# V's high part against both parts of the probabilities in one product, and an fp32 row in front of the split

## What was changed

`values` multiplies V's high part with the high and the low part of the probabilities in one matmul of 448 columns, whose halves land side by side in the bank; V's low part with the probabilities' high part adds 224 columns to the first half. So 24 matmuls stand in place of 36. VectorE then adds the bias to the first half into an fp32 row `ao32`, and the second half onto it; ScalarE copies the row to fp16, and VectorE takes the difference. ScalarE's copy, VectorE's difference and the output jobs each come a step later than before. The PSUM bank comes free after VectorE's second addition. To make room the ring of layer 0's queries has four places in place of five.

```diff
 
 
     k3 = [(0, "K", k, (3, 0)), (1, "K", k, (3, 1)), (2, "Q", k, 3)]
-    outs = [(6, "out", k, 0), (7, "out", k, 1)]
+    outs = [(7, "out", k, 0), (8, "out", k, 1)]
     if k >= ITEMS:
         return outs
     x = k + 1
 
 
         kk = sb("kk", [P, KRING, 2, M], F16)
-        q0 = sb("q0", [P, KRING, 2, 2, S], F16)
+        q0 = sb("q0", [P, 4, 2, 2, S], F16)
         vflat = sb("v", [P, 2, 2 * MT * 512], F16)
         v = vflat[:, :, :].rearrange("p y (x m n) -> p y x m n", x=2, m=MT)
         cT = sb("cT", [P, 2 * KT * M], F16)
         ptflat = sb("pt", [P, 2 * 12 * 2 * S], F16)
         pt = ptflat[:, :].rearrange("p (y c b n) -> p y c b n", y=2, c=12, b=2)
         ao_hi, ao_lo = sb("aohi", [P, 8, S], F16), sb("aolo", [P, 8, S], F16)
+        ao32 = sb("ao32", [P, S])
         shared_rows = sb("rows", [P, 8 * D])
         xq = shared_rows[0:ST, 0:2 * D].rearrange("p (t d) -> p t d", t=NT)
         fin = xq
             return 0 if k < L0_ITEMS else (k + 1) % 2
 
         def q_at(k, e):
-            return q0[:, (4 * k + e) % KRING, :, :, :] if k < L0_ITEMS else q1[:, e, :, :, :]
+            return q0[:, e, :, :, :] if k < L0_ITEMS else q1[:, e, :, :, :]
 
         def k_at(k, e):
             return kk[:, (4 * k + e) % KRING, :, :]
 
 
         names = ["job_full", "job_hi", "job_free", "scores_ready", "ttr_done", "exp_done", "r_scaled", "r_done", "p_hi", "p_lo",
-                 "pv_ready", "ao_hi_done", "ao_lo_done", "q_spread", "xq_loaded", "x_stats", "x_mv", "xn_pool",
+                 "pv_ready", "ao_first", "ao_sum", "ao_hi_done", "ao_lo_done", "q_spread", "xq_loaded", "x_stats", "x_mv", "xn_pool",
                  "xn_done", "res_loaded", "res_biased", "bo_loaded", "bo_scaled", "f_stats", "f_mv", "fin_pool", "fin_step", "x_ready",
                  "stored", "parts_stored", "parts_loaded", "mask_loaded", "mask_ready", "piece_hi", "piece_lo",
                  "small", "late_loaded", "scaled", "norm_scaled", "q_zeroed", "hl_zeroed", "experts_loaded"]
                     if 4 * gg == plan.items[k].n0:
                         pe.wait_ge(s["job_free"], plan.index["V", k, MT - 1] + 1)
                     if opens and tile >= 1:
-                        pe.wait_ge(s["ao_lo_done"], tile)
+                        pe.wait_ge(s["ao_sum"], tile)
                     first_head = plan.items[k].unit(4 * gg - plan.items[k].n0)[0]
                     for m in range(MT):
                         n = min(P, M - m * P)
-                        for x, (p_part, v_part) in enumerate(((0, 0), (0, 1), (1, 0))):
+                        for v_part in range(2):
                             for b in range(2):
                                 h = first_head + b
                                 at = h % L.group * L.dh
-                                last = nc.tensor.matmul(ps_pv[at:at + L.dh, 0, 0:S],
-                                                        v[0:n, k % 2, v_part, m, h * L.dh:(h + 1) * L.dh],
-                                                        pt[0:n, gg % 2, p_part * MT + m, b, :],
-                                                        start=(m == 0 and x == 0), stop=(m == MT - 1 and x == 2),
+                                both = pt[0:n, gg % 2, m:m + MT + 1:MT, b, :] if v_part == 0 else pt[0:n, gg % 2, m, b, :]
+                                o = ps_pv[at:at + L.dh, 0, 0:(2 - v_part) * S]
+                                if v_part == 0:
+                                    o = o.rearrange("p (x n) -> p x n", x=2)
+                                last = nc.tensor.matmul(o, v[0:n, k % 2, v_part, m, h * L.dh:(h + 1) * L.dh], both,
+                                                        start=(m == 0 and v_part == 0),
+                                                        stop=(m == MT - 1 and v_part == 1),
                                                         tile_position=(0, at), skip_group_check=True)
                     last.then_inc(s["pv_ready"], 1)
 
 
                 def output_high(tile):
 
-                    act.wait_ge(s["pv_ready"], plan.tile_groups(tile))
-                    x, column = bias_column(tile)
-                    nc.scalar.activation(ao_hi[:, ao_slot(tile), :], ps_pv[:, 0, 0:S], ACT.Identity,
-                                         bias=biases[x]["bv"][:, column:column + 1]).then_inc(s["ao_hi_done"], 1)
+                    act.wait_ge(s["ao_sum"], tile + 1)
+                    nc.scalar.activation(ao_hi[:, ao_slot(tile), :], ao32[:, :], ACT.Copy)\
+                        .then_inc(s["ao_hi_done"], 1)
 
                 for x in range(2):
                     for n in ("bk", "bq", "bv"):
                 for n in range(plan.total):
                     if n < NU:
                         exponential(n)
-                    gg = (n - 3 - PV_LAG) // 4
-                    if n % 4 == (3 + PV_LAG) % 4 and 0 <= gg < NU // 4 and plan.group_tile(gg)[3]:
+                    gg = (n - 4 - PV_LAG) // 4
+                    if n % 4 == (4 + PV_LAG) % 4 and 0 <= gg < NU // 4 and plan.group_tile(gg)[3]:
                         k, e, _, _ = plan.group_tile(gg)
                         output_high(4 * k + e)
                     for r in plan.at[n]:
                                                    scalar=rnorm[:, n % 4:n % 4 + 1], in1=hl[:, n % HL, 0, 0:M],
                                                    op0=ALU.mult, op1=ALU.subtract).then_inc(s["p_lo"], 1)
 
+                def output_sum(tile):
+
+                    dve.wait_ge(s["pv_ready"], plan.tile_groups(tile))
+                    if tile >= 1:
+                        dve.wait_ge(s["ao_lo_done"], tile)
+                    x, column = bias_column(tile)
+                    nc.vector.tensor_scalar(ao32[:, :], ps_pv[:, 0, 0:S], biases[x]["bv"][:, column:column + 1],
+                                            None, ALU.add).then_inc(s["ao_first"], 1)
+                    dve.wait_ge(s["ao_first"], tile + 1)
+                    nc.vector.tensor_tensor(ao32[:, :], ps_pv[:, 0, S:2 * S], ao32[:, :], ALU.add)\
+                      .then_inc(s["ao_sum"], 1)
+
                 def output_low(tile):
 
                     dve.wait_ge(s["ao_hi_done"], tile + 1)
-                    x, column = bias_column(tile)
-                    nc.vector.scalar_tensor_tensor(out=ao_lo[:, ao_slot(tile), :], in0=ps_pv[:, 0, 0:S],
-                                                   scalar=biases[x]["bv"][:, column:column + 1],
-                                                   in1=ao_hi[:, ao_slot(tile), :], op0=ALU.add, op1=ALU.subtract)\
-                      .then_inc(s["ao_lo_done"], 1)
+                    nc.vector.tensor_tensor(ao_lo[:, ao_slot(tile), :], ao32[:, :], ao_hi[:, ao_slot(tile), :],
+                                            ALU.subtract).then_inc(s["ao_lo_done"], 1)
 
                 def scale_constants():
 
                     closes = plan.closes(k)
                     if n < NU:
                         masked_minimum(n)
-                    gg = (n - 4 - PV_LAG) // 4
-                    if n % 4 == (4 + PV_LAG) % 4 and 0 <= gg < NU // 4 and plan.group_tile(gg)[3]:
-                        tile_k, e, _, _ = plan.group_tile(gg)
-                        output_low(4 * tile_k + e)
+                    for late, evict in ((1, output_sum), (2, output_low)):
+                        gg = (n - 3 - late - PV_LAG) // 4
+                        if n % 4 == (3 + late + PV_LAG) % 4 and 0 <= gg < NU // 4 and plan.group_tile(gg)[3]:
+                            tile_k, e, _, _ = plan.group_tile(gg)
+                            evict(4 * tile_k + e)
                     for r in plan.at[n - 1] if n else ():
                         low_part(r)
                     if 2 <= n < NU + 2:
```

## The computation

```python
# layer 0: 16 heads of 64; layer 1: 16 heads of 32
q = x @ Wq + bq;  k = ctx @ Wk + bk;  v = ctx @ Wv + bv
attn = softmax(q @ k.T / sqrt(dh) + mask, axis=-1)     # 224 x 750 per head
o    = attn @ v                                        # 224 x dh per head
x    = x + tanh(gate) * (concat_heads(o) @ Wo + bo)
```

## The kernel as it stood

| | |
|---|---|
| median of 3 runs | 2445.33 us (2444.87 to 2453.47) |
| profiled execution | 2452.19 us, span 2450.4 us |
| TensorE busy | 2068.0 us (84%), 14,428 matmuls |
| VectorE busy | 1748.5 us (71%), 2,988 instructions |
| ScalarE busy | 1492.3 us (61%), 2,618 instructions |
| GpSimd busy | 1046.7 us (43%) |
| mean granted TensorE clock | 0.916 of full speed |

### Profiler output for the unedited kernel

One profiled execution on the slowest core, in us unless ns is written; L12 is line 12 of the kernel. 1 busy time (PEld: TensorE's weight loads), 2 busy tenths in 40 slices (PEclk: granted clock), 3 DMA queues, 4 the chain that ended last, 5 costly groups with the idle time before them and its releaser, 6 DMA issues. The chain is left out here.

```text
span 2450.4 us, 39998 instructions
## 1 busy us (share of the span) xinstructions
PE 2068.0 (84%) x14428; PEld 1317.5 (54%) x14428; DVE 1748.5 (71%) x2988; ACT 1492.3 (61%) x2618; POOL 1046.7 (43%) x1928
## 2 busy tenths in 40 slices
PE   5889799797979979798688878787887876699999
PEld 3456566565656656565455555555555554344444
DVE  3788678677867867787776778878878787464332
ACT  3677577666757766675666677777777777230000
POOL 1244546446454644645455545546454554210000
PEclk8899899898989989899898889898988998799999
DMA  6355554645555464555655767677766767400001
GB/s 167 91 118 115 111 109 83 145 82 117 115 112 106 88 144 81 116 115 113 157 121 98 153 135 154 117 159 146 127 144 120 156 115 142 116 36 35 35 0 60
DMA packets 751489, 272.94 MB, mean 111 GB/s; under 512 B 713128, under 2 KB 719272, under 8 KB 749248
## 3 DMA queue, kind: packets, MB, share of 16 engines
q1 hardware_dynamic: 745680, 269.06, 52.8%
q10 hardware_dynamic: 5616, 1.38, 0.3%
HBM read 70.90 MB, written 23.30 MB: 38 GB/s over the span
## 5 line engine op out<-in xcount | busy, mean ns | idle before, releaser
L861 DVE CUSTOM_DVE_ANT_0 A_slots<-ps_ring,A_neg 112x750 f32<-112x750 f32 x512 | 480.9, 939 | 301.4 <-PE ps_ring L569 254.0
L871 DVE SCALAR_TENSOR_TENSOR A_hl<-A_slots,A_rnorm,A_hl 112x750 f16<-112x750 f32 x512 | 524.0, 1023 | 124.1 <-ACT A_hl L747 117.7
L737 ACT ACTIVATE A_slots<-A_slots,A_mins 112x750 f32<-112x750 f32 x512 | 467.7, 914 | 217.5 <-DVE A_mins L861 215.7
L980 POOL TENSOR_SCALAR A_rnorm<-A_sums 112x1 f32<-112x1 f32 x512 | 186.6, 364 | 915.7 <-ACT A_slots L737 903.6
L747 ACT ACTIVATE A_hl<-A_slots,A_rnorm 112x750 f16<-112x750 f32 x512 | 468.6, 915 | 169.5 <-DMA A_pt<-A_hl 110.3
L589 PE MATMUL ps_pv<-A_pt,A_v 128*64 128x224 f16 (+3 forms) x4608 | 293.8, 291 | 103.1 <-DMA A_pt<-A_hl 72.9
L982 POOL TENSOR_TENSOR A_rnorm<-A_rnorm,A_minus_one 112x1 f32<-112x1 f32 x512 | 346.1, 676 | 42.6
L589 PEld LDWEIGHTS ps_pv<-A_pt,A_v 128*64 128x64 f16 (+3 forms) x4608 | 250.5, 115 | 154.6 <-issue 108.4
L568 PE MATMUL ps_ring<-A_kk,arena 128*112 128x375 f16 x512 | 175.3, 344 | 77.8 <-DVE A_mins L861 44.3
L728 ACT ACTIVATE A_kk<-ps_tr,A_bk 64x375 f16<-64x375 f32 x254 | 144.3, 568 | 81.5 <-PE ps_tr L637 78.4
L635 PE MATMUL ps_tr<-A_cT,arena 128*128 128x375 f16 x508 | 171.1, 337 | 17.9 <-DVE A_cT L808 9.8
(11 more groups left out here) (192 smaller groups left out, 4221.0 us busy)
## 6 DMA issues: line engine op xcount, KB each, us to landing
ctx_parts<-A_cT SPq DMA_DIRECT2D x8, 1500.0 KB, 6.0
A_cT<-ctx_parts SPq DMA_DIRECT2D x8, 1500.0 KB, 8.3
A_rows<-in_ctx_dram SPq DMA_DIRECT2D x48, 224.0 KB
A_pt<-A_hl SPq DMA_TRANSPOSE x512, 3.5
arena<-_ffn_expert_weights_dram SPq DMA_DIRECT2D x8, 1024.0 KB, 6.4
A_rows<-in_x_dram SPq DMA_DIRECT2D x16, 448.0 KB, 4.4
x_after<-A_rows SPq DMA_DIRECT2D x16, 448.0 KB, 3.1
A_rows<-x_after SPq DMA_DIRECT2D x16, 448.0 KB, 4.3
```

Source lines behind the costliest of these rows:

```text
L737: nc.scalar.activation(slots[:, n % PS, :], slots[:, n % PS, :], ACT.Exp, bias=mins[:, n % 4:n % 4 + 1], scale=-1.0, accum_out=sums[:, n % ...
L861: nc.vector.tensor_tensor_reduce(out=slots[:, n % PS, :].rearrange("p (c n) -> p c n", c=2), in0=ps_ring[0:ST, 2 * (n % 2):2 * (n % 2) + 2 ...
L871: nc.vector.scalar_tensor_tensor(out=hl[:, n % HL, 1, 0:M], in0=slots[:, n % PS, :], scalar=rnorm[:, n % 4:n % 4 + 1], in1=hl[:, n % HL, 0 ...
L980: nc.gpsimd.tensor_scalar(r, total, 1.0 / WSCALE, None, ALU.mult).then_inc(s["r_scaled"], 1)
```

## Forecast, written ahead of the run

TensorE was taken to set layer 0's pace, level with VectorE in layer 1. 2445 us plus 11 and 12 for VectorE's additions, nothing for later output jobs, less 5 for TensorE, gave about 2463 us, between 2440 and 2495.

## Timing with the edit

The kernel now needs 3.3% more time.

The changed kernel takes 2532.45 us (median of 4 runs, 2526.02 to 2537.44) against 2447.07 us before (median of 4): a ratio of 1.0332, 95% interval 1.0308 to 1.0357, or 85 us more.

What follows compares the result with a forecast made beforehand.

Steps and rivals of the forecast that it cites:

- The product: TensorE's 128 groups, 24 matmuls for 36: streaming-bound, 1.7 us either way; gain nothing, at most some 5 us of hand-offs.
- the sum: Whole kernel: 2445 + 11 + 12 - 5, about 2463 us, with a few us taken off for TensorE.
- The strongest rival: TensorE's groups after a wait: 12 fewer weight loads and matmuls save 0.2 us each, 25 us; no separate chance given.
- The later output jobs: Output jobs a step later: plus nothing, since they keep their distance to their input.
- The additions: VectorE, 96 tiles: some 80 us more; a fifth let through in layer 0, 11 us, almost half in layer 1, 12 us.
- The strongest way to the other side: 128 groups gain 0.2 us each, 25 us, additions hide in VectorE's idle time: near 2425 us; no separate chance given.
- The range: Whole kernel: 2463 us, between 2440 and 2495; chances: faster by over 0.5% 0.10, within 0.5% 0.32, slower 0.58.

## Afterwards

### Why the prediction was wrong

The main cause of the measured 85 us is twofold, and each part was timed alone. Moving the output jobs and evictions a step later, with nothing else changed, cost 56 us; VectorE's two added instructions per tile, with only the smaller query ring beside them, cost 52 us. Together they overlap: on top of the later schedule the rest of the change cost 31 us more (2532.45 against 2501.23 us). The product alone took 2.5 us less (ratio 0.9991, 0.9978 to 1.0003), which isn't told from nothing.

- **The product, forecast at no gain or 5 us at most: right**, though the sum then took off the full 5. The group took 1.92 us with 36 matmuls and 1.90 with 24. Two heads write to different rows of the bank and their matmuls run side by side, so the group lasts as long as it takes to stream 4,032 columns per side: about 1.7 us by the 0.43 ns per column of a full-width product, and 0.26 us for the last matmul. The Trainium skill, "TensorE: Matmul & The Clock Gate", section "Part 3: Packing small matmuls — row/col tiling", states that small matmuls at different tile positions of the array, column tiles among them, run concurrently. The trace agrees: 224 columns start every 47 ns, 0.21 ns per column, where a full-width matmul of 375 takes 160 ns, 0.43 per column. The strongest rival, that 12 fewer matmuls save 25 us, fell with it.
- **The later output jobs, forecast at nothing "which keep their distance to their input": the step that failed, 56 us.** The distance in steps was kept, in time it was not. Take an even item of layer 0, which carries the two output jobs of the sequence that ended. Its step 6 holds TensorE's scores alone once its output job is gone. TensorE runs through it ahead of VectorE and stops at the output job for the difference: 2.87 us or more in front of each of eight output jobs of layer 0 after the change, and of none before. The 5 us of each output job are then still to be done. Step 8 has the scores, `values`, an output job, a K job and a Q job in a row and took 10.9 us where it had taken 5.7, while VectorE stood idle 7.5 us for the next scores and, behind it, TensorE waited 2.5 us for the bank of the second output. The scores have two places to be written to, so TensorE and VectorE can't be more than two units apart, and work that one has too much of in one step is made up only in part from its idle time in another. Of the 54 us between the profiled executions, 25 came in layer 0 (35 in seven even items, less some 10 in the others) and 28 in layer 1. Of these, 21 us lie in the six items after its first, where the output job met a K job in step 8 as well. With step 6 filled again by one K job in each even item of layer 0 (and two more moved in the first item of layer 1) the kernel took 9 us more than before, not 56. The 21 us of layer 1, where nothing was moved, stayed, and 4.4 us of what the filling gave came in the first item, which has no output job. Putting the output jobs back to steps 6 and 7 in the changed kernel gained nothing (2533.31 us): TensorE then waited 3.5 us for the difference in each even item, and what followed ran at half its clock.
- **The additions, forecast at 80 us of VectorE's time of which 23 reach the end: right in the 80, wrong in the share and in the place.** Busy time of the three eviction instructions rose by 80.0 us (42.9 + 37.6 + 42.4 for 42.9). Alone they cost 52 us: two thirds of the 80 came through, where I had let less than a third through. I let a fifth through in layer 0 because TensorE was busier there (268 against 230 of 300 us) and almost half in layer 1, where both were level. It was the other way round: of 3.4 us added per item about 2.5 came through on average in layer 0, and 0.8 in the later items of layer 1. In both layers the steps that hold the additions grew by most of what was added, one of layer 0 by 0.79 of 0.84 us, because VectorE has no gap in nearly all of them; the four of an item together by 2.8 us in even items of layer 0, 2.4 in odd ones and 3.0 in layer 1. What differed is how much the other steps of the item gave back: 2.2 us in layer 1, 1.1 in even items, nothing in odd ones, which grew by 0.8 more. Busy shares over 300 or 600 us show neither.
- **The strongest way to the other side**, an end near 2425 us, needed the additions hidden and the product worth 0.2 us a group; neither was so.
- **The range, 2440 to 2495 us, was too narrow for two terms that both came out larger.** It had no case for the schedule at all, which alone took the kernel to 2501 us.

The Trainium skill, "Perfetto Trace Analysis", section "Optimization Strategy", says that the most contended engine can change over time in a kernel and that interleaving such regimes can help. The runs here agree, on a scale of some 5 us: moving K jobs into steps where TensorE ran dry gave back 47 us without the additions, and 26 us with them.

What stays open. Why the filling gave back 26 us with the additions and 47 without was not isolated; the item steps show that odd items took 3.7 us more with it in the first case and the same in the second. Nor was it timed what the moved K jobs would give the kernel before, so how much of the 47 us is a price of the later output jobs is open. The smaller query ring was not timed by itself. Of the 8.4 us per even item the two new waits are 5.4; the rest is spread over several steps and was not told apart. Filling step 6 in layer 1 too, where 21 us of the later schedule stayed, was not tried.

### What to carry to other kernels

- When in-order engines walk one list of steps and can be only two units apart, cost a change in the steps it touches: sum each engine's instructions in that step and see which has no gap. Then look whether the steps behind it hold idle time of that engine: here they gave back 2.2 of 3.0 us in one layer and nothing in the odd items of the other. Shares of busy time over a layer pointed to the wrong layer.
- Moving a piece of work a step later isn't free because its input comes later too. It empties one step and fills another; move something else into the hole. Here one K job in each even item of layer 0, and two in one item of layer 1, decided over 47 us. Check also what the move gives without the change, so that its own gain isn't taken for a cure.
- Before rewriting a product for fewer and wider matmuls, see whether the old ones already run back to back, bound by their columns. Here they did, and the rewriting alone was worth 2.5 us, within noise; what it asked of the eviction was the price.

### What the runs showed of the hardware

- A wait of TensorE can cost more than its length. With the output jobs back at their old steps TensorE waited 3.51 us and the granted clock was 0.50 (1.2 GHz) from 552 to 557 us, so that matmuls of 512 columns started 0.43 us apart in place of 0.215, until the clock was 1.00 (2.4 GHz) again. The thirteen matmuls up to the rise of the clock cost 2.8 us more, nearly as much as the wait, and it was much the same in all seven even items. In the changed kernel a wait of 2.88 us before the same job was followed by matmuls 0.215 us apart and the clock stayed at 1.00. The length of the wait doesn't tell it alone: in layer 1 of the changed kernel the granted clock was 0.50 already from 1550 to 1552 us, and the output job started at it behind a wait of 1.68 us. The Trainium skill, "TensorE: Matmul & The Clock Gate", section "HAM oscillation — how this bites in real kernels", describes such a loop of waits and restarts at the slower clock; the 3.51 us wait agrees.
- Matmuls of 448 and of 224 columns in alternation run side by side in two column groups as well as equal ones do: 1.90 us for 24, against 1.92 us for 36 of 224, with 64 columns of V, and 1.89 against 1.90 us with 32.
